# The last bias of a two-layer graph network: a one-row product per block, or one addition per block on VectorE

## What was changed

In the second layer the bias row is no longer put into each block by a one-row product ahead of the block's own products. Instead, two such products at the start of the layer put the bias, spread over all 128 partitions, into the second half of the two banks of `b_ps`, which the blocks do not write. VectorE, having added the residual to a block, then adds this half of the bank in a second addition; the bank is freed by the second addition.

```diff
+        bias_spread = sem("bias_spread")
+        resid_added = sem("resid_added")
...
+                if layer:
+                    pe.wait_ge(b_read, N_WIN)
+                    for j in range(HALF):
+                        mm = nc.tensor.matmul(b_ps[:, j, F_OUT:2 * F_OUT], ones[0:1, :], b2b_s[:, :], start=True, stop=True)
+                    mm.then_inc(bias_spread, 1)
...
                         into = b_ps[0:P, j, 0:F_RES[layer]]
-                        if layer:
-                            nc.tensor.matmul(into, ones[0:1, :], b2b_s[:, :], start=True, stop=False)
                         for k in range(MB):
                             mm = nc.tensor.matmul(into, hT[:, k, j * P:(j + 1) * P], w_last[layer][:, k, :],
-                                                  start=(k == 0 and layer == 0), stop=(k == MB - 1))
+                                                  start=(k == 0), stop=(k == MB - 1))
...
-                        nc.vector.tensor_tensor(y, b_ps[:, j, 0:FR], resid[:, j0 + j, :], ALU.add).then_inc(b_read, 1)
+                        nc.vector.tensor_tensor(y, b_ps[:, j, 0:FR], resid[:, j0 + j, :], ALU.add).then_inc(resid_added, 1)
+                        dve.wait_ge(resid_added, n + 1)
+                        nc.vector.tensor_tensor(y, y, b_ps[:, j, FR:2 * FR], ALU.add).then_inc(b_read, 1)
                         dve.wait_ge(b_read, v + 1)
...
+                if layer:
+                    dve.wait_ge(bias_spread, 1)
```

## The program it belongs to

```python
def _gin_agg(h, src, dst, eps, n_nodes):
    agg = jax.ops.segment_sum(h[src], dst, num_segments=n_nodes)
    return (1.0 + eps) * h + agg
h = _gin_agg(x, src, dst, eps1, n)
h = jax.nn.relu(h @ W1a + b1a)        # 256 -> 512
h = jax.nn.relu(h @ W1b + b1b)        # 512 -> 512
h = _gin_agg(h, src, dst, eps2, n)
h = jax.nn.relu(h @ W2a + b2a)        # 512 -> 512
out = h @ W2b + b2b                   # 512 -> 256
x = _layernorm(x + out, axis=-1)
```

## The kernel as it stood

| what | before |
|---|---|
| time, median of 3 runs | 3890.94 us (3888.61 to 3894.24) |
| the profiled execution: its own time, its span | 3902.54 us, 3900.8 us |
| TensorE matmul busy | 3497.1 us (90% of the span) |
| GpSimd busy | 2896.0 us (74%) |
| VectorE busy | 1296.8 us (33%) |
| ScalarE busy | 765.7 us (20%) |
| granted TensorE clock, mean | 0.964 of full speed |

### Profiler output for the unedited kernel

How to read it: one execution, slowest core, us unless ns; L and a number is a source line. 1 busy time by engine, 2 the same in 40 slices (tenths; PEclk the granted TensorE clock), 3 DMA queues, 4 the chain that set the end, 5 groups by cost and what they waited for, 6 DMA issues and landing times.

```text
span 3900.8 us, 68963 instructions
## 1 busy us (share of the span) xinstructions
PE 3497.1 (90%) x12080; PEld 2200.5 (56%) x12080; DVE 1296.8 (33%) x4877; ACT 765.7 (20%) x1564; POOL 2896.0 (74%) x3044
## 2 busy tenths in 40 slices
PE   5999999899999999999979999989898998998898
PEld 4766766666666666666634444444444444444444
DVE  3222222222222222222234444344343443443343
ACT  1222222222222222222211111111111111111111
POOL 7777777777777777777577777777777777777774
PEclk9999999999999999999989999999999999999999
DMA  5444444444444444444378888888878887887885
GB/s 153 135 132 137 130 136 130 134 130 129 135 129 136 128 136 130 128 135 128 101 232 242 241 259 242 256 243 242 256 242 257 242 255 235 241 257 240 256 243 167
DMA packets 318999, 729.04 MB, mean 187 GB/s; under 512 B 87565, under 2 KB 136280, under 8 KB 318610
## 3 DMA queue, kind: packets, MB, share of 16 engines
q0 software_dynamic: 194032, 596.05, 51.7%
q1 hardware_dynamic: 110976, 118.12, 9.2%
q10 hardware_dynamic: 13602, 11.57, 1.0%
HBM read 681.42 MB, written 44.04 MB: 186 GB/s over the span
## 4 chain that ended last, share of the span: by engine, by line
POOL 32%; PE 31%; issue 15%; ACTq 9%; DMA 6%; SPq 3%; DVE 2%; ACT 1%; POOLq 1%; DVEq 0%
POOL rows L567 32%; PE sum_ps L681 18%; ACTq L367 7%; PE b_ps L747 5%; DMA resid<-in_x 4%; PE a_ps L722 3%; PE sum_ps L694 2%; ACTq L357 2%; PE t_ps L711 1%; SPq L410 1%; DMA rows<-hidden,src_idx 1%; PE b_ps L745 1%; PE sum_ps L666 1%; SPq L367 1%; DVE z L1031 1%
## 5 line engine op out<-in xcount | busy, mean ns | idle before, releaser
L681 PE MATMUL sum_ps<-rows,onehot 128*128 128x256 f32 (+1 forms) x5182 | 1836.5, 500 | 116.2 <-DMA rows<-in_x,src_idx 82.4
L567 POOL DMA_INDIRECT rows<-hidden,src_idx x1511 | 1440.4, 953 | 500.8 <-issue 461.9
L567 POOL DMA_INDIRECT rows<-in_x,src_idx x1524 | 1454.2, 954 | 467.9 <-issue 459.1
L681 PEld LDWEIGHTS sum_ps<-rows,onehot 128*128 128x128 f32 x5182 | 981.3, 195 | 853.1 <-issue 565.8
L983 DVE TENSOR_SCALAR onehot<-iota,dst_rel 128x128 fp32r<-128x128 f32 x3360 | 695.2, 299 | 8.0
L1031 DVE SCALAR_TENSOR_TENSOR z<-own,own_scale,sum_ps 128x256 f32<-128x256 f32 (+1 forms) x224 | 137.4, 614 | 1533.9 <-PE sum_ps L694 1525.6
L722 PE MATMUL a_ps<-aT,w1b_s 128*128 128x256 f32 x1792 | 396.0, 379 | 0.6 <-ACT aT L837 0.6
L747 PE MATMUL b_ps<-w2a_s,hT 128*128 128x512 f32 x896 | 393.8, 593 | 0.6 <-ACT hT L837 0.6
L722 PEld LDWEIGHTS a_ps<-aT,w1b_s 128*128 128x128 f32 x1792 | 341.2, 190 | 46.4 <-ACT aT L837 1.0
L711 PE MATMUL t_ps<-ident,z 128*128 128x128 f32 x672 | 128.9, 316 | 203.9 <-ACT hT L831 123.4
L747 PEld LDWEIGHTS b_ps<-w2a_s,hT 128*128 128x128 f32 x896 | 170.6, 190 | 190.9 <-issue 187.2
(11 more groups left out here) (72 smaller groups left out, 1519.1 us busy)
## 6 DMA issues: line engine op xcount, KB each, us to landing
fetched<-hidden SPq DMA_DIRECT2D x3392, 2.0 KB
fetched<-in_x SPq DMA_DIRECT2D x3320, 1.0 KB
fetched<-hidden ACTq DMA_DIRECT2D x3264, 2.0 KB
hidden<-staged SPq DMA_DIRECT2D x112, 256.0 KB, 2.3
own<-hidden SPq DMA_DIRECT2D x112, 256.0 KB
fetched<-in_x ACTq DMA_DIRECT2D x1672, 1.0 KB
rows<-in_x,src_idx POOLq DMA_INDIRECT x1524, 2.8
rows<-hidden,src_idx POOLq DMA_INDIRECT x1511, 6.2
```

What stands on the lines that cost most here:

```text
L567: pool.indirect_dma_start(out=rows_at(layer, j, t, t + 1), out_offset=None, in_=table[layer][0:N_NODES, :], in_offset=bass.IndirectOffsetO ...
L681: mm = nc.tensor.matmul(into, onehot[:, j % 2, 1 + t, :].bitcast(F32), tile, start=(t == 0 and not shared), stop=(cut_short and t == LAST_ ...
```

## Expected

It took GpSimd's back-to-back gathers to bound the second layer; 2 us from GpSimd's waits, about 3 us from TensorE's earlier finish and a small net in the last half made about 6 us: 3884.5 us, range 3875 to 3892 us.

## Measured

Run time stayed within half a per cent, down by 0.2%.

The changed kernel took 3884.1 us (median of 20 runs) against 3891.4 us before (20 runs): a ratio of 0.998, with a 95% interval of 0.9973 to 0.9987, so some 7 us or 0.2% faster. One run of each kernel (4133.99 and 9063.54 us) lay in a slow state of the chip and is left out of the ratio. The profiled executions shown here are single ones: that of before is 11 us above its median, that of after lies on its median. So the traces tell where time goes, and the medians how much.

A forecast was written before the change was run, and what follows sets the result against it.

The forecast's parts named there:

- the lag: End of the second layer: TensorE, still catching up after GpSimd's last gather, arrives about 3 us earlier.
- the ring: GpSimd's waits for TensorE to free ring places: about 7 us real, of which 2 us was given as gain.
- GpSimd bounds the layer: Second layer: GpSimd issues gathers back to back, about 1.25 us each; TensorE runs behind it and has room.
- most of TensorE's saving vanishes: Second layer's 112 blocks: about 69 us less TensorE work, of which about 6 us in sum comes through.
- the last half: Last half of the second layer: saves 1.24 us of product, pays about 0.5 to 0.9 us for the additions.
- Next to none of either lies on GpSimd's path: Second layer: TensorE's 69 us saved and VectorE's 53 us added lie almost wholly off GpSimd's path, so most vanishes.
- The way it would have ended slower: VectorE, waiting for the residual, holds up the ring: whole 53 us without saving, 3944 us; slower by over 0.2%: chance 0.06.
- low halves that hold up the ring: Second layer: VectorE waits for the residual and holds the low halves back in order, which would hold up the ring.

## Review

### Why the prediction was right in its sum and wrong in its parts

The prediction said 3884.5 us; the kernel took 3884.1 us against 3891.4 us before (ratio 0.998, 0.9973 to 0.9987). It was right in what bounds the layer. That its sum came out is luck: two terms were too small on opposite sides.

The main cause: the one-row product held TensorE, which sums the gathered rows some way behind GpSimd (the lag) and frees the buffers that GpSimd fills again (the ring). Taking it away is worth about 15 us; the addition that replaces it gives about 7 us back, because VectorE makes it after its wait for the residual. With the product gone and no second addition the kernel took 3875.8 us (ratio 0.9962, 0.9947 to 0.9977); with the product and the addition both in every block 3900.08 us (ratio 1.0026, 1.0017 to 1.0036).

**Right: GpSimd bounds the layer, and most of TensorE's saving vanishes.** The 1,511 gathers of 0.95 us with pauses of 0.30 us fill 1,892 of the 1,907.5 us between the first one's start and the last one's before, and the pace did not change. A saving of 87 us on TensorE gave 15 us, and a second one-row product per block, 49 us more of TensorE, cost 8 us (ratio 1.0021): about a sixth each way, by intervals that leave 9 to 21 us and 4 to 12 us. Most of the rest turned into waits: TensorE's waits for ScalarE's copies of the transposes grew from 123.1 to 174.7 us, for `z` from 47.4 to 60.5 us and for rows from 11.0 to 20.1 us. Of the 51.6 us more for the copies some 17 came with the second addition: without it that wait was 157.6 us. A further part may have gone to the clock, which the prediction did not look at: the mean granted clock fell from 0.964 in the trace before to 0.959 in the one after; what that cost is not shown.

**Right in kind, too small: what comes through.** The prediction priced the product at 0.62 us a block, from its start to the start of the block's first own product. The half's whole product fell from 5.00 to 3.45 us, so it was 0.78 us a block: 87 us in place of 69. The gain by a smaller lag at the end was put at 3 us, the one by the ring at 2 us, and the last half at some tenths. With the change made only in the last three halves the kernel gained about 4 us (ratio 0.999, 0.9981 to 1.0), with the complement about 4 us as well (0.9989, 0.9979 to 1.0). In the traces TensorE started the last window's sum 2.96 us after the start of the last gather in place of 10.74 us, and the stretch from the first gather's start to the last one's shortened by 3.7 us.

**Wrong: that the additions lie on no path but the end's.** "Next to none of either lies on GpSimd's path" was the step that failed for VectorE. The prediction counted the additions for 0.5 to 0.9 us in the last half. They cost about 7 us, nearly all of it in the layer; from the last `z` to the end it was 15.0 us with the second additions and 14.4 us without, both at full clock. Where the residual comes late, it releases VectorE's additions and statistics; these release ScalarE's square root, then its 36 DMA issues of 13.3 us (rows of the table that it fetches one by one), and only then the copies of the transposes that TensorE waits for. With the second addition in each of a half's two blocks, the square root came 0.9 us later after the start of the residual's addition (3.68 in place of 2.77 us, medians), and so did TensorE's next transposes, which end its wait (19.57 in place of 18.70 us). That an engine is only a third busy said nothing about it. The order of the additions shows it: with the same two, but the bias added before the residual is waited for, the kernel took 3875.69 us (ratio 0.9963, 0.9949 to 0.9976), as fast as without the second addition, and the transposes came after 18.58 us.

**The way it would have ended slower** was named rightly in kind (VectorE, which waits for the residual, holds back others), but it works through ScalarE's copies and in the halves with a late residual only: about 7 us and not 53. The path that the prediction named, low halves that hold up the ring, stayed small: beyond the usual 0.30 us GpSimd waited for them 4.6 - 15 x 0.30 = 0.1 us before and 7.2 - 20 x 0.30 = 1.2 us after.

The Trainium skill, "TensorE: Matmul & The Clock Gate", section "Architectural detail: the array is 16× 32×32, not 1× 128×128", says that ScalarE's and VectorE's queues are strictly first in, first out. The trace agrees: the transposes that the copy `hT` needs were begun at 3502.90 us, yet it started at 3510.21 us, with 13.03 us of idle time before it put down to issue. What remains open is how the 15 us split between lag and ring. In the traces of the kernel before and of the one without product and second addition, TensorE's last sum came 11.0 us closer behind the last gather (18.7 to 7.7 us, to the start of the last `z`) and the stretch of the gathers was 6.1 us shorter; that points to the lag as the larger part, but these are single executions, and the intervals of the two partial changes reach to 1.0.

### What to carry to other kernels

Work taken from an engine that runs behind the pace setter is worth what it shortens of the lag at the end and of the ring's waits, here a sixth of it. Work put on an engine with much idle time is priced by where in its program order it stands: ahead of the wait for a late transfer it cost nothing that the runs can tell, behind it the 0.9 us of a half went down the chain to other engines. So, before moving an operation to an idle engine, look up which of its waits ends last there, and put the operation ahead of that wait.

### What the runs showed of the hardware

A product with one row is no cheaper than one with 128. Ahead of each block's own products it cost 0.78 us a block (half's product 5.00 to 3.45 us), while the block's eight passes of 128 rows take 1.73 us together, 0.22 us each; a second one-row product to another bank half cost 0.43 us a block (5.00 to 5.87 us a half), 0.22 us a pass again. So the first costs some 0.35 us beyond its two passes; the waits of the weight loads at these lines (60.8 us of issue in 110 times before the one-row products) show a pause there and not its reason:

```profile
PEld b_ps L745 <- issue: 60.8, 110, 1.5
```

The Trainium skill, "TensorE: Matmul & The Clock Gate", section "Step-by-step: what each phase is for", says of the weight load that the count of rows does not matter to its time. The trace agrees: in the kernel before, a weight load of one row took 184 ns at the median and one of 128 rows 190 ns.

An addition of 128 x 256 fp32 elements took the same time with both operands in SBUF (425 ns) as with one in PSUM (421 ns), in the kernel that adds the bias first.

TensorE's granted clock fell with its waits. In the kernel before, TensorE waited from 2960.5 to 2967.6 us for ScalarE's copy; the mean granted clock was 0.98 from 2960.5 to 2962.0 us and 0.50, the lower of the two levels that the traces show, from 2962.0 to 2968.8 us. The clock was at half for a part of 23 of the 24 waits of over 1 us for these copies in the second layer before, and of 23 of 25 after. The kernels in which TensorE waited longer for these copies had the lower clock over a whole run: 0.967 to 0.974 with the second one-row product (97.9 us of such waits in the trace), 0.961 to 0.970 before (123.1 us), 0.954 to 0.961 in the changed kernel (174.7 us). That a part of the work taken from TensorE was given back in a slower clock is likely; no run here shows how much.
